# Attention prologue of image 0: four row-maximum products read the unstacked halves, and the V products move between them

**Profile.** The page is one execution under the profiler, slowest core; times in us unless marked ns, Lnnn a source line. Parts: engine busy times, 40 slices in busy tenths (PEclk is TensorE's granted clock), DMA queues, the critical chain, the costliest instruction groups (busy, mean ns, idle before and its releaser), DMA issues. The chain is left out here.

```text
span 2688.1 us, 37294 instructions
## 1 busy us (share of the span) xinstructions
PE 2572.4 (96%) x12200; PEld 2093.6 (78%) x12200; DVE 1786.5 (66%) x2007; ACT 1960.1 (73%) x2152; POOL 1777.4 (66%) x780
## 2 busy tenths in 40 slices
PE   6999999999999999999999999995799999999995
PEld 5788887888878788787887878884578888888884
DVE  6665656656566665666656566652888888888861
ACT  4777767677776777767777677764478888888873
POOL 3768778687777877778787786866154546464633
PEclk9999999999999999999999999997799999999997
DMA  4333323332333323234232252332001010101000
GB/s 110 77 73 94 84 64 94 84 95 63 85 82 83 108 54 94 78 74 121 47 101 78 62 130 49 82 83 79 32 18 62 31 62 31 62 31 62 31 32 31
DMA packets 56146, 189.36 MB, mean 70 GB/s; under 512 B 8100, under 2 KB 10407, under 8 KB 56103
## 3 DMA queue, kind: packets, MB, share of 16 engines
q1 hardware_dynamic: 56102, 188.80, 25.8%
HBM read 54.55 MB, written 33.55 MB: 33 GB/s over the span
## 5 line engine op out<-in xcount | busy, mean ns | idle before, releaser
L901 POOL TENSOR_TENSOR p_l<-p_f,p_u 128x1024 fp32r<-128x1024 f32 x512 | 1224.2, 2405 | 359.9 <-ACT p_u L571 328.0
L566 ACT ACTIVATE p_f<-slot 128x1024 f32<-128x1024 f32 x512 | 524.4, 1024 | 369.4 <-PE slot L411 364.9
L695 DVE TENSOR_REDUCE neg_max<-slot 128x1 f32<-128x1024 f32 x512 | 608.6, 1221 | 254.1 <-PE slot L383 250.4
L571 ACT CAST p_u<-p_f 128x1024 fp32r<-128x1024 f32 x512 | 538.5, 1052 | 16.2
L425 PE MATMUL av<-p_u,v_on 128*128 128x512 f32 x1024 | 329.4, 403 | 7.4 <-ACT rec L579 3.9
L430 PE MATMUL av<-p_l,v_on 128*128 128x512 f32 x1024 | 322.2, 396 | 3.5 <-POOL p_l L901 3.5
L409 PE MATMUL slot<-qry,key 128*128 128x512 f32 x1024 | 323.8, 397 | 1.4 <-DVE qry L703 1.4
L427 PE MATMUL av<-p_u,v_lo 128*128 128x512 f32 x1024 | 323.4, 397 | 0.0
L411 PE MATMUL slot<-qry,key 128*128 128x512 f32 x1024 | 320.5, 394 | 0.0
L1523 DVE SCALAR_TENSOR_TENSOR conv<-y_pad,tap,conv 128x1024 f32<-128x1024 f32 x224 | 288.2, 1287 | 39.5 <-ACT conv L1314 31.0
L383 PE MATMUL slot<-key,qry 128*128 128x512 f32 x1024 | 288.7, 394 | 4.1 <-DVE v_lo L687 3.1
(11 more groups left out here) (190 smaller groups left out, 4938.5 us busy)
## 6 DMA issues: line engine op xcount, KB each, us to landing
qry<-qk_u SPq DMA_DIRECT2D x128, 256.0 KB, 4.8
key<-qk_u SPq DMA_DIRECT2D x128, 256.0 KB, 4.4
key<-qk_l SPq DMA_DIRECT2D x64, 256.0 KB, 5.1
qry<-qk_l SPq DMA_DIRECT2D x64, 256.0 KB, 4.6
yt<-in_x SPq DMA_DIRECT2D x16, 1024.0 KB, 5.2
layer_out<-yt SPq DMA_DIRECT2D x16, 1024.0 KB, 4.1
y_in<-layer_out SPq DMA_DIRECT2D x16, 1024.0 KB, 4.9
out<-res SPq DMA_DIRECT2D x16, 1024.0 KB, 4.0
```

What stands on the lines that cost most here:

```text
L566: nc.scalar.activation(p_f[:, g % WHOLE_RING, :], src[:], ACT.Exp, scale=SCALE).then_inc(it.free, 1)
L571: nc.scalar.copy(p_u[:, g % RING, :], p_f[:, g % WHOLE_RING, :]).then_inc(p_u_ready, 1)
L695: nc.vector.tensor_reduce(neg_max[:, i:i + 1], src[:], AX.X, ALU.max, negate=True).then_inc(it.free, 1)
L901: nc.gpsimd.tensor_tensor(p_l[:, g % RING, :], p_f[:, g % WHOLE_RING, :], p_u[:, g % RING, :].bitcast(F32), ALU.subtract).then_inc(p_l_rea ...
```

**Old kernel.**

| what | value |
| --- | --- |
| median of 3 runs | 2691.74 us (2691.2 to 2693.57) |
| the profiled execution's own time | 2689.83 us |
| its span in the profile | 2688.1 us |
| mean granted clock of TensorE | 0.981 |
| PE busy | 2572.4 us, 96% |
| DVE busy | 1786.5 us, 66% |
| ACT busy | 1960.1 us, 73% |
| POOL busy | 1777.4 us, 66% |

**Computes.**

```python
xn_flat = group_norm(x, n_weight, n_bias).reshape(B, Cc, N)      # N = 1024
qkv = jnp.einsum('oc,bcn->bon', qkv_w, xn_flat) + qkv_b[None, :, None]
q, k, v = ...                                                    # NH = 4 heads, dh = 64
a = jax.nn.softmax(jnp.einsum('bhci,bhcj->bhij', q, k) * sc, axis=-1)
o = jnp.einsum('bhij,bhcj->bhci', a, v).reshape(B, Cc, N)
proj = jnp.einsum('oc,bcn->bon', p_w, o) + p_b[None, :, None]
x = x + proj.reshape(B, Cc, H, W)
```

**Modification.** The slots of the prologue get another order: two maxima, the first half of V, two maxima, the second half of V, four maxima. The first four row-maximum products no longer read the stacked tiles. Each half of 512 columns is now two matmuls of 64 rows that accumulate, q_u by k_u and q_u by k_l, straight from `qk_u` and `qk_l`; the first of them waits until VectorE has written `qk_l` of K. The other four wait for the stacked tiles as before. VectorE lowers the first half of V after the third maximum and the second half after the fifth; before, it did so ahead of the first maximum and after the second.

```diff
-HEAD_ORDER = ([("group", False), ("group", True), ("qk", 0, 0), ("qk", 0, 1), ("v", 0), ("v", 1)]
-              + [("max", 0, i) for i in range(8)] + [("maxT", 0)])
+HEAD_ORDER = [("group", False), ("group", True), ("qk", 0, 0), ("qk", 0, 1), ("max", 0, 0), ("max", 0, 1), ("v", 0),
+              ("max", 0, 2), ("max", 0, 3), ("v", 1), ("max", 0, 4), ("max", 0, 5), ("max", 0, 6), ("max", 0, 7),
+              ("maxT", 0)]
...
             qk(head_slots, 1, 0, 1)
+            def first_scores(i):
+
+                if i == 0:
+                    it = head_slots["qk", 0, 1]
+                    pe.wait_ge(it.free, it.filled)
+                to = head_slots["max", 0, i]
+                pe.wait_ge(to.free, to.emptied)
+                left = qk_u[0:HD, 0, i * P:(i + 1) * P]
+                for n in halves:
+                    nc.tensor.matmul(to.tile[:, n], left, qk_u[0:HD, 1, n], start=True, stop=False)
+                    mm = nc.tensor.matmul(to.tile[:, n], left, qk_l[0:HD, 1, n], start=False, stop=True)
+                mm.then_inc(to.full, 1)
+
             pe.wait_ge(weights_split, 3)
+            first_scores(0)
+            first_scores(1)
             values(head_slots, 0)
+            first_scores(2)
+            first_scores(3)
             values(head_slots, 1)
-            for i in range(JT):
+            pe.wait_ge(stacked1[0], 4 * DMA)
+            for i in range(4, JT):
                 row_scores(head_slots, 0, 0, i)
...
             lower_qk(head_slots, 1, 0, 1)
-            lower_v(head_slots, 0, 0)
             for i in range(JT):
                 row_max(head_slots, 0, i)
-                if i == 1:
+                if i == 2:
+                    lower_v(head_slots, 0, 0)
+                if i == 4:
                     lower_v(head_slots, 0, 1)
```

**Effect.** New time over old: 1.0023, so close to no change.

| what | before | after |
| --- | --- | --- |
| median | 2692.0 us (2690.1 to 2698.35, 8 runs) | 2698.03 us (2695.36 to 2699.37, 8 runs) |
| ratio | | 1.0023, 95% interval 1.0014 to 1.0032 |
| the profiled execution's own time | 2689.83 us | 2698.7 us |
| its span | 2688.1 us | 2697.0 us |
| mean granted clock | 0.981 | 0.979 |

The change makes the kernel 6.0 us slower, by the ratio 3.8 to 8.6 us. VectorE, ScalarE and GpSimd do the same work; what grew is the prologue.

A forecast was written before the change was run, and what follows sets the result against it. VectorE was taken to set the prologue's pace, up to the eighth maximum, though PE was busy 96% overall. Order 2.0 us plus clock 1.5 gave 3.5, so 2691.74 + 3.5 = 2695.2 us, range 2692.0 to 2698.5.

The forecast's parts named there:

- VectorE sets the pace, and a delay there shifts everything behind it, one for one: Prologue: the second pass can't begin before VectorE's eighth maximum, ending at 42.48 us; any delay there moves everything behind it equally.
- The order's own cost: Prologue: PE's wait for K's lower part and V between the maxima end the last maximum at 44.5 us, 2.0 later.
- the third maximum was reckoned: VectorE in the prologue: finishes two maxima near 30.6 us, then idles for V's first half until the third, near 32.9.
- the fifth was reckoned: VectorE in the prologue: the fifth maximum starts near 38.6 us, after V's second half ends on PE near 38.1.
- The clock's share: PE after its wait for K's lower part: half pace would add 2 to 4 us; 1.5 taken as likely share.
- The other side: Prologue: PE keeps fast pace, maxima start 2.6 us earlier, V's slot comes free sooner; about 2690 us, no separate chance given.
- The second half of V now takes the slot of the first, so PE starts it only then: PE in the prologue: V's second half starts only after VectorE lowers the first, at 35.3 us, and ends near 38.1.
- The 64-row products: PE's first two maxima: eight matmuls at about 0.235 us each, done at 29.0 us.

**Why the prediction was right in kind and short in size.**

The main cause: to take the first maxima earlier, PE must wait 2.6 us for K's lower part before it does anything else, time in which it used to compute V; the two halves of V then stand between the maxima, where VectorE waits for them, and the wait also brings TensorE's clock to half (granted clock 0.53 over V's first half). VectorE was idle for 10.8 us between K's lower part and the last maximum, before for 3.8. The kernel went from 2692.0 to 2698.03 us (ratio 1.0023, 1.0014 to 1.0032). With ten extra matmuls in that wait and nothing else changed it took 2694.8 us (ratio 1.0013, 1.0004 to 1.0021), and with a further five in the second wait 2694.98 us (1.0013, 1.0003 to 1.0022). So roughly half of the loss, about 3 us, is the clock, and the other half is the order. The intervals of 1.0023 and 1.0013 overlap a little; that the clock was full and 4.2 us were saved in the prologue is read from the traces (20.12 instead of 24.33 us from K's lower part to the second pass, with both waits filled), which is more than the medians show: the two profiled executions are only 3.2 us apart at their end, and what took the rest isn't shown.

- "VectorE sets the pace, and a delay there shifts everything behind it, one for one": right. The image loads of the changed kernel stay 8.2 to 8.3 us behind those of before from 250 to 710 us, between traces whose second pass began 8.1 us apart; at the end they are 8.9 us apart.
- The order's own cost was forecast as 2.0 us: the maxima gain a head start, V's two halves take it back, and the idle of VectorE is moved rather than filled. With the clock at full the prologue took 2.7 to 2.8 us longer than before (19.93 and 20.12 against 17.28 us), the times 2.6 and 3.3 us. Right in mechanism, and 0.6 to 0.8 us too small by the traces: the sum went from one product to its reader without the short steps between them. With the clock at full, the third maximum was reckoned 5.8 us after K's lower part and came after 6.35; the fifth was reckoned after 11.5 and came after 12.4. Part of it is that a maximum began 1.23 us after the first of its four matmuls, which the sum gave 0.94 us.
- The clock's share is the term that was mis-sized. The prediction gave 2 to 4 us as its price if the wait brought the clock down and took 1.5 as the likely share. In the changed kernel's trace the half pace cost 0.9 us in the first two maxima, 2.2 in V's first half and 1.3 in its second, 4.4 us; by the medians about 3 us. The row that bore on it was there: in the kernel before, a wait of 3.11 us left TensorE at half clock for the maxima that followed, but there VectorE paced all but the first of them, and the fall cost about 0.6 us (the third maximum began 1.26 us after its product at a granted clock of 0.50, the first 0.66 us after its own at 1.00). The change puts the same fall ahead of V, where PE sets the pace.
- 2.0 + 1.5 = 3.5 us was forecast and 6.0 came, so the predicted 2695.2 us was 2.8 us low, though inside the range of 2692.0 to 2698.5 us, by 0.5 us. The chance of 0.77 for a change within 0.2% went to the wrong side: the ratio's middle is 0.23%, and its interval holds 0.2%.
- The other side, that the earlier maxima reach the end because V's slot comes free sooner: the head start was there, 2.3 us at the first maximum, but the slot wasn't what spent it. With V's second half one place earlier, in a slot of its own, the kernel took 2696.95 us, and 2695.17 us with ten extra matmuls in the first wait as well, no better than the 2694.8 us of the shared slot with those ten.
- "The second half of V now takes the slot of the first, so PE starts it only then": that wait was in the trace (1.52 us), but taking it away moved the wait to the sixth maximum's slot.
- The 64-row products, which the sum priced at PE's pace alone, add little: in the old order they took 2692.57 us, ratio 1.0005 (0.9996 to 1.0014). The interval leaves room for a few us, and the prologue was 1.4 us longer in that trace, so part of what is put down to the order above may be theirs. The new order with the old stacked tiles took 2698.28 us, the full loss, although its PE waited 5.5 us and not 2.6: in its trace the clock was back at full within V's first half and held over the second, and the first maxima took half as many matmuls. So reading the unstacked halves made PE's wait 2.9 us shorter and gained nothing at the end.

What stays open: how much of the clock's price each execution pays. The changed kernel's eight runs spread over 4.0 us, and only one of them has a trace, one of the four slower ones at a mean granted clock of 0.979; the other four had 0.980 or 0.981.

**What to carry to other kernels.**

An engine's wait that holds back independent work can be paid twice, as here: once for the work that used to fill it, and once more if the engine's clock falls and what follows is paced by that engine. Before moving a product ahead of another, see what the second was hiding behind. And when a wait can't be avoided, a few matmuls that nobody reads are a cheap test of what the clock costs: here ten of them, 2.5 us of added work, made the kernel 3 us faster than the change without them.

**What the runs showed of the hardware.**

The same wait needn't have the same effect. In the changed kernel PE had spent V's first half at a granted clock of 0.53 and was back at full when it waited 1.5 us ahead of V's second half; that half then took 4.24 us at clock 0.66. With the earlier wait filled and the clock full throughout, the same unfilled wait was followed by 2.93 us at clock 1.00. An earlier stretch at the lower clock isn't enough to tell the two apart: with the new order and the stacked tiles V's first half ran at 0.63, PE then waited 2.0 us, longer than in the changed kernel, and V's second half took 2.97 us at clock 1.00. Nor did the clock fall as soon as work resumed: in the changed kernel the first matmuls behind the wait of 2.57 us still ran 0.24 us apart, and the pace halved about 1 us later. What decides it isn't shown.

A matmul of 64 rows costs as much as one of 128: 0.23 to 0.24 us from start to start for 512 columns at full clock, for the 64-row products of the first maxima (starts at 28.32, 28.55 and 28.78 us with both waits filled) as for the 128-row products of K in the kernel before (23.04, 23.27 and 23.51 us). At the lower clock it was 0.43 us for both (64 rows: 37.88, 38.31 us with the 64-row products in the old order; 128 rows: 18.47, 18.90 us, products of Q in the kernel before). Splitting 128 stacked rows into two products of 64 therefore doubles PE's time. The Trainium skill, TensorE: Matmul & The Clock Gate, "Back-to-back issue gap", gives the isolated gap by the columns alone, N / 2.4 + 2.5 ns, an estimate of 216 ns for 512 columns; the trace's 235 ns is a little above that, and agrees in that the rows do not enter.
